# Two graph layers on one core: first stage begun with one tile instead of four, the other three summed at its end

**Trace summary.** How to read it: one execution, slowest core, us unless ns; L and a number is a source line. 1 busy time by engine, 2 the same in 40 slices (tenths; PEclk the granted TensorE clock), 3 DMA queues, 4 the chain that set the end, 5 groups by cost and what they waited for, 6 DMA issues and landing times.

```text
span 605.1 us, 6464 instructions
## 1 busy us (share of the span) xinstructions
PE 544.7 (90%) x1952; PEld 348.4 (58%) x1952; DVE 414.0 (68%) x750; ACT 277.4 (46%) x489; POOL 100.0 (17%) x115
## 2 busy tenths in 40 slices
PE   0954396989999999999999999898999999999997
PEld 0321242444444444557777777676787787777875
DVE  2545767959694314237678888869777877877875
ACT  4254120200101011225667668777666666666663
POOL 0000000000000000004455656789000000000000
PEclk9978599898999999999999999999999999999999
DMA  8999989999396686810000000007999999999931
GB/s 352 399 425 398 420 299 413 391 371 381 132 345 201 216 292 219 312 62 1 1 2 1 1 1 1 2 1 227 357 356 358 385 345 376 359 356 381 359 134 35
DMA packets 62044, 146.19 MB, mean 242 GB/s; under 512 B 2480, under 2 KB 8768, under 8 KB 59456
## 3 DMA queue, kind: packets, MB, share of 16 engines
q1 hardware_dynamic: 56944, 142.61, 63.8%
q10 hardware_dynamic: 5072, 3.23, 1.8%
HBM read 143.74 MB, written 2.10 MB: 241 GB/s over the span
## 4 chain that ended last, share of the span: by engine, by line
PE 75%; DVE 8%; DMA 8%; SPq 5%; ACT 2%; issue 2%; DVEq 0%; ACTq 0%
PE ps L949 22%; PE ps L1013 18%; PE ps L1019 10%; DMA slots<-adj_t 5%; SPq L341 4%; PE ps L1049 4%; PE ps L998 4%; PE ps L941 4%; PE ps L943 4%; PE ps L942 4%; DMA slots<-adj 3%; DVE accs L842 2%; DVE adj_lo L852 1%; PE ps L1005 1%; PE ps L936 1%
## 5 line engine op out<-in xcount | busy, mean ns | idle before, releaser
L852 DVE TENSOR_TENSOR adj_lo<-units,adj_hi 128x2048 fp32r<-128x2048 f32 x64 | 149.1, 2333 | 37.0 <-ACT adj_hi L576 37.0
L576 ACT ACTIVATE adj_hi<-units 128x2048 fp32r<-128x2048 f32 x64 | 122.8, 1922 | 61.8 <-PE ps L1019 61.8
L949 PE MATMUL ps<-strips,feat 128*128 128x512 f32 x248 | 117.5, 620 | 24.1 <-ACT feat L478 24.1
L1013 PE MATMUL ps<-adj_hi,mixed_hi 128*128 128x512 f32 x256 | 101.4, 396 | 1.2 <-ACT adj_hi L576 1.2
L949 PEld LDWEIGHTS ps<-strips,feat 128*128 128x128 f32 x248 | 49.7, 202 | 89.3 <-issue 77.3
L1013 PE MATMUL ps<-adj_hi,mixed_lo 128*128 128x512 f32 x256 | 99.9, 390 | 0.0
L430 POOL TENSOR_TENSOR accs<-accs,prods 128x512 f32<-128x512 f32 x32 | 45.4, 1418 | 318.0 <-DVE accs L842 317.7
L565 ACT ACTIVATE prods<-ps,node 128x128 f32<-128x128 f32 x256 | 69.7, 385 | 33.1 <-PE ps L943 25.6
L949 PE MATMUL ps<-slots,feat 128*128 128x512 f32 x144 | 72.2, 637 | 7.5 <-ACT feat L478 7.5
L1019 PE MATMUL ps<-adj_lo,mixed_hi 128*128 128x512 f32 x256 | 70.8, 398 | 1.3 <-DVE adj_lo L852 1.3
L720 DVE TENSOR_TENSOR part<-part,strips 128x3072 f32<-128x3072 f32 (+6 forms) x27 | 60.3, 2232 | 12.6 <-DMA strips<-adj_t 11.0
(11 more groups left out here) (103 smaller groups left out, 520.9 us busy)
## 6 DMA issues: line engine op xcount, KB each, us to landing
units<-adj_t SPq DMA_DIRECT2D x64, 1024.0 KB, 7.0
slots<-adj_t SPq DMA_DIRECT2D x25, 1024.0 KB, 13.1
slots<-adj SPq DMA_DIRECT2D x5, 2048.0 KB, 18.0
strips<-adj_t SPq DMA_DIRECT2D x4, 1792.0 KB, 16.8
strips<-adj_t SPq DMA_DIRECT2D x4, 1536.0 KB, 16.0
strips<-adj_t SPq DMA_DIRECT2D x4, 1280.0 KB, 14.5
strips<-adj_t SPq DMA_DIRECT2D x4, 1024.0 KB, 9.5
strips<-adj_t SPq DMA_DIRECT2D x8, 512.0 KB, 4.3
```

The costliest lines, as they stand in the source:

```text
L576: nc.scalar.activation(adj_hi[u % 2][:, :], unit[u], ACT.Copy).then_inc(s_hi, 1)
L852: nc.vector.tensor_tensor(adj_lo[u % 2][:, :], unit[u], adj_hi[u % 2][:, :].bitcast(F32), ALU.subtract).then_inc(s_lo, 1)
L949: ins = nc.tensor.matmul(total[c][:, :], feat[:, k, :], chunk_of(k, c), start=k == 0, stop=False)
L1013: nc.tensor.matmul(out_bank[h][:, :], m, adj_hi[u % 2][:, j * CH:(j + 1) * CH], start=False, stop=False)
```

**Starting point.**

| What | Value |
|---|---|
| profiled execution | 606.84 us, span 605.1 us |
| PE busy | 544.7 us (90%) |
| DVE busy | 414.0 us (68%) |
| ACT busy | 277.4 us (46%) |
| DMA moved | 146.19 MB, mean 242 GB/s |
| ACT copy of 128x2048 (L576), mean | 1922 ns |
| load of 1024 KB into slots from adj_t, issue to landing | 13.1 us median |
| load of 512 KB of strip, issue to landing | 4.3 us median |

**Computes.**

```python
# x: 4096 x 128, adj: 4096 x 4096 (not symmetric), all float32
def gnn0(input, adj, W):
    d = jnp.sum(adj, axis=1) ** (-0.5)             # row sums of adj
    A = adj * d[:, None] * d[None, :]
    return (A @ input) @ W.T

def gnn1(h, adj, W1, W2, b):                       # W1 128x16, W2 16x128x128
    node = h @ W1
    x = jnp.einsum('nk,nkf->nf', node, jnp.einsum('nc,kcf->nkf', h, W2))
    return relu(adj @ x + node @ b)

x = x + gnn0(relu(layernorm(x)), adj, W)
x = x + gnn1(relu(layernorm(x)), adj, W1, W2, b)
```

**Change tried.** Place 0 is now tile 31 alone. Places 1 to 7 are tiles 0 to 27 as before, and tiles 28 to 30 become place 8, run by the code that closed the seven chunks. Their natural rows are loaded in six halves of 1 MB through two slots, and their seven chunks of `adj_t` as "last rows". The far part of every place now reaches to column 3968, so that places 4 to 7 have one too; the ring of early strips has 19 chunks, not 22, and the other 3 hold far parts 4 and 5. The eighth chunk's units are loaded in another order, and later.

```diff
+def place_of(k):
+    return (k + 3) // 4
+def begin(p):
+    return 4 * p - 3 if p > 0 else 0
...
+FAR_SLOT = {1: 4, 2: 3, 3: 3, 6: 6, 7: 6}
+LAST_SLOT = [7, 10, 6, 8, 3, 0, 11]
+HALF_SLOT = [1, 2]
+X_LOTS = [(31, 32), (0, 16), (16, 31)]
+LAST_UNITS = [1, 2, 4, 5, 7, 6, 3, 0]
...
-    TR, LR = 22, 12
+    TR, LR = 19, 12
...
+    LB = begin(NC)          # 29
+    REST = T - LB           # 3
...
+        def far_from(q):
+            return min(q + E, NM) * CH
         def far_width(q):
-            return (NC - 1 - (q + E)) * CH
+            return (T - 1) * P - far_from(q)
...
+            def load_last_rows(chunks):
+                a = tile_of(LB) * P
+                for c in chunks:
+                    sp.dma_start(slots[:, LAST_SLOT[c], 0:REST * CH]..., adj_t[a:a + REST * P, c * CH:(c + 1) * CH]...)
+            def load_half(i):
+                a, b_ = (tile_of(LB) + i // 2) * P, (i % 2) * UJ * CH
+                sp.dma_start(half_of(i), adj[a:a + P, b_:b_ + UJ * CH]).then_inc(s_half[i % 2], 16)
...
             load_x(0)
-            for k in range(G):
-                load_natural(k)
-                load_strip(k)
-                if k == 1:
-                    load_x(1)
+            sp.dma_start(slot_run(0, 2), adj[tile_of(0) * P:(tile_of(0) + 1) * P, :]).then_inc(s_nat, 16)
+            load_strip(0)
+            load_x(1)
             load_far(1)
             load_panel(1)
-            load_strips(G, 2 * G - 1)
-            sp.wait_ge(s_natsum, 2 * G)
+            load_strips(begin(1), begin(2) - 1)
+            sp.wait_ge(s_natsum, far_summed(1))
             load_far(2)
-            load_strip(2 * G - 1)
+            load_strip(begin(2) - 1)
             load_panel(2)
-            load_strips(2 * G, 3 * G)
-            sp.wait_ge(s_natsum, 3 * G)
+            load_strips(begin(2), begin(3))
+            sp.wait_ge(s_natsum, far_summed(2))
             load_far(3)
+            sp.wait_ge(s_step, begin(2))
             load_panel(3)
-            load_strips(3 * G, 4 * G)
-            sp.wait_ge(s_natsum, 4 * G)
+            load_strips(begin(3), begin(4))
+            sp.wait_ge(s_natsum, far_summed(3))
             for q in range(4, NC):
-                sp.wait_ge(s_step, (q - 1) * G)
+                if q == 5 or q == 7:
+                    sp.wait_ge(s_natsum, far_summed(q - 1))
+                sp.wait_ge(s_step, begin(q - 1))
+                load_far(q)
                 load_panel(q)
                 if q == 4:
                     load_x(2)
-                if q < NM:
-                    load_strips(q * G, (q + 1) * G)
-                else:
-                    load_last_rows()
-                load_last_units(q - 1)
-            sp.wait_ge(s_step, NM * G)
-            load_last_units(NM)
-            sp.wait_ge(s_done, NM - E - 1)
-            load_last_units(NC)
+                load_strips(begin(q), begin(q + 1))
+            load_last_rows(range(2))
+            sp.wait_ge(s_natsum, far_summed(NM))
+            load_last_rows([2])
+            for i in range(2 * REST):
+                if i >= 2:
+                    sp.wait_ge(s_natsum, half_summed(i - 2))
+                load_half(i)
+            sp.wait_ge(s_step, begin(NM))
+            load_last_rows(range(3, NM))
+            sp.wait_ge(s_natsum, half_summed(2 * REST - 1))
+            load_unit(1, NM * CH)
+            load_unit(2, NM * CH)
+            sp.wait_ge(s_step, LB)
+            load_unit(4, NM * CH)
+            load_unit(5, NM * CH)
+            for u, c in ((7, 0), (6, 2), (3, 4), (0, 5)):
+                sp.wait_ge(s_done, c + 1)
+                load_unit(u, NM * CH)
...
+            for i in range(2 * REST):            # ScalarE
+                act.wait_ge(s_half[i % 2], 16 * (i // 2 + 1))
+                nc.scalar.activation(half_of(i), half_of(i), ACT.Copy,
+                                     accum_out=natsum[:, NC + i % 2, i // 2:i // 2 + 1]).then_inc(s_natsum, 1)
+            roots(NC, REST)
...
-            for k in range(NM * G):              # TensorE
+            for k in range(LB):
...
             pe.wait_ge(s_feat, T)
-            pe.wait_ge(s_last_rows, 16 * (NM - E - 1))
+            pe.wait_ge(s_last_rows, 16 * NM)
             for c in range(NM):
-                for k in range(NM * G, T):
+                for k in range(LB, T):
```

More of the change, by code:

```diff
@@ L24, in wait, with tile_of, index_of @@
         eng.wait_ge(self.sem, self.base + self.n)
+def tile_of(k):
+    return (k - 1) % 32
+def index_of(t):
+    return (t + 1) % 32
+def place_of(k):
+    return (k + 3) // 4
+def begin(p):
+    return 4 * p - 3 if p > 0 else 0
 def group_at(p):
-    return 7 if p == 0 else p - 1
+    return p - 1
 UNIT_SLOT = {(1, 1): 8, (2, 1): 9, (3, 1): 10, (4, 1): 11,
              (2, 2): 12, (3, 2): 0, (4, 2): 1, (5, 2): 2,
[6 rows of a table removed]
-FAR_SLOT = {1: 4, 2: 3, 3: 4}
-X_LOTS = [(28, 32), (0, 16), (16, 28)]
-LAST_UNITS = [(1, 5), (5, 5), (3, 7), (4, 7), (7, 7), (0, 8), (2, 8), (6, 8)]
[5 rows of a table added]
+FAR_SLOT = {1: 4, 2: 3, 3: 3, 6: 6, 7: 6}
[3 more added lines that the diff above has]
+LAST_UNITS = [1, 2, 4, 5, 7, 6, 3, 0]
 E = 3
@@ L75, in two_graph_layers @@
     NM = NC - 1
-    LATE = (E + 2) * G
+    LATE = begin(E + 2)
+    LB = begin(NC)
+    REST = T - LB
     assert F == P and NC == 8 and NU == 8 and G == UJ
@@ L99, in two_graph_layers @@
         ln = sb("ln", [P, T, 2])
-        natsum = sb("natsum", [P, 4, G])
-        rows = sb("rows", [P, T])
-        root = sb("root", [P, T])
+        natsum = sb("natsum", [P, NC + 2, G])
+        rows = sb("rows", [P, NC + 1, G])
+        root = sb("root", [P, NC + 1, G])
         dnew = sb("dnew", [P, G])
@@ L131, in two_graph_layers @@
         with ExitStack() as early:
-            strips = alloc(early, "strips", [P, TR, CH])
+            strips = alloc(early, "strips", [P, TR + 3, CH])
         prods = sb("prods", [P, G, 2 * KQ * F])
@@ L146, in two_graph_layers @@
         adj_lo1 = sb("adj_lo1", [P, UJ * CH], F32R)
-        assert K * F == UJ * CH and TR * CH == G * 2 * KQ * F + G * KQ * F + 2 * CH + 2 * K * F
+        assert K * F == UJ * CH and (TR + 3) * CH == G * 2 * KQ * F + G * KQ * F + 2 * CH + 2 * K * F
         assert LR * CH == G * 2 * KQ * F + G * KQ * F
@@ L180, in two_graph_layers @@
         s_w = sem("weights_landed")
-        s_nat = [sem(f"natural_landed{i}") for i in range(2)]
-        s_far = [sem(f"far_landed{i}") for i in range(3)]
+        s_nat = sem("natural_landed")
+        s_half = [sem(f"natural_half_landed{i}") for i in range(2)]
+        s_far = [sem(f"far_landed{i}") for i in range(NM)]
         s_panel = [[sem(f"panel_landed{h}{i}") for i in range(E + 1)] for h in range(2)]
@@ L242, in at @@
             return buf[:, bass.ds(start, size)]
-        def tile_of(k):
-            return G * group_at(k // G) + k % G
         def panel_places(q):
-            return range(q, min(q + E, NC - 1) + 1)
+            return range(q, min(q + E, NM) + 1)
         def strip_runs(k):
-            p = k // G
-            if p == NM:
+            p = place_of(k)
+            if p == NC:
                 return []
@@ L275, in chunk_of @@
         def chunk_of(k, c):
-            p, q = k // G, c + 1
-            if (p, q) in UNIT_SLOT:
-                return slots[:, UNIT_SLOT[p, q], (k % G) * CH:(k % G + 1) * CH]
+            p, q = place_of(k), c + 1
+            t = k - begin(p)
+            if p == NC or (p, q) in UNIT_SLOT:
+                home = LAST_SLOT[c] if p == NC else UNIT_SLOT[p, q]
+                return slots[:, home, t * CH:(t + 1) * CH]
             slot = strip_base(k)
@@ L300, in slot_run, with far_part, half_of, far_summed @@
             return slots[:, first:first + n, :].rearrange("p s i -> p (s i)")
-        def natural(k):
-            return slot_run(2 * (k % 2), 2)
+        def far_from(q):
+            return min(q + E, NM) * CH
         def far_width(q):
-            return (NC - 1 - (q + E)) * CH
+            return (T - 1) * P - far_from(q)
+        def far_part(q):
+            n = G * far_width(q)
+            if q in FAR_SLOT:
+                return slot_run(FAR_SLOT[q], -(-n // (UJ * CH)))[:, 0:n]
+            return strips[:, TR:TR + 3, :].rearrange("p c i -> p (c i)")
         def far_of(q, t):
             n = far_width(q)
-            return slot_run(FAR_SLOT[q], NC - 1 - (q + E))[:, t * n:(t + 1) * n]
+            return far_part(q)[:, t * n:(t + 1) * n]
+        def half_of(i):
+            return slot_run(HALF_SLOT[i % 2], 1)
+        def far_summed(q):
+            return 1 + q * G
+        def half_summed(i):
+            return far_summed(NM) + i + 1
         @block.sync
         def _(sp):
[L314 to L318, removed]
             def load_strip(k):
@@ L323, in load_strip @@
                     sp.wait_ge(s_step, used)
-                    sp.wait_ge(s_strip_added, min(used, G * NM))
+                    sp.wait_ge(s_strip_added, min(used, begin(NM)))
```

(93 more changed lines are left out.)

**Predicted.** First stage bound by loads until about 130 us, then by TensorE; an earlier start, then new load waits, put the eighth chunk near 274 us for 264.67: +9 us, taken as 8, giving 611 us (602 to 617, 8 in 10).

**After the run.** The kernel now needs 4.0% more time.

| | before | after |
|---|---|---|
| median | 603.38 us | 629.18 us |
| ratio | | 1.0403 (95% interval 1.0345 to 1.0462) |
| profiled execution, span | 606.84 us, 605.1 us | 627.89 us, 626.1 us |
| DMA moved | 146.19 MB | 151.69 MB |
| PE busy | 544.7 us | 547.8 us |

The change made the kernel 4% slower, about 24 us by the ratio. The two profiled spans differ by 21.0 us, somewhat less than the medians, because the execution of before that was profiled took 3.5 us more than its median.

The account below looks back on a forecast made before the run.

Parts of the forecast that it names:

- a wait of about 14 us: Before the last place: loads need about 38 us after step 25, TensorE has 24.1 us of work, so it idles.
- the hand-over of two slots to ScalarE: End of first stage: halves going two at a time through ScalarE, 1.9 us each, stretch 31 us of loading to about 38.
- The early gain: Start of first stage: place 1 near 44 us, 28 us earlier; place 3 near 114 us, 135.64 before.
- these 28: Place 1: 28 us earlier start, near 44 us for 72.1, with 13 MB instead of 24 MB loaded by its panel.
- Places 3 to 6: Middle of first stage: they take 26.8 + 3 x 24.9 us from near 114 us, so step 25 ends near 215.
- The sum: End of first stage: eighth chunk begins near 274 us for 264.67, nothing later changes; +9 us, taken as 8.

**Why the prediction was right in its direction and wrong in its size.**

The forecast was 611 us, 8 us slower, within 602 to 617. The kernel took 629.18 us for 603.38: slower, but by three times as much, and outside the range.

**Main cause, forecast and shown.** The kernel became slower mainly because the loads for the new last place (12.6 MB with the strip ahead of them) stand in the queue behind the last strip of place 7, whose buffer is free only after step 25 (the end of place 6), and can't land within place 7's 24.0 us of matmuls. The forecast was a landing 38 us after that step and a wait of about 14 us; measured were 38.4 and 14.52 us. With the same bytes but the six natural halves put ahead of that strip in the queue (four went out during place 6, two just behind it), and two of them summed ahead of place 7, the wait was 1.41 us and the kernel took 613.07 us, 1.0113 of the kernel before for 1.0403: 15 us by the traces and some 17 by the ratios, of the 24. How the 38.4 us divide between the bytes (31 us at 404 GB/s, an estimate) and the hand-over of two slots to ScalarE, as the forecast had it, no run separates. The Trainium skill (DMA: Bandwidth & Descriptors, Anatomy of one DMA — SWDGE (gpsimd) path) says that a semaphore wait is served by the issuing sequencer before dispatch, and that the DMA engines only consume their queues. The trace agrees for SyncE's queue: the issues behind the strip came from 223.67 us on, right behind step 25's end at 223.27.

**Clock behind that wait, missed.** The last place was charged at full clock, 20.3 us. It took 23.2: the granted clock was 0.59 in the idle stretch and 0.50 in the first 4 us of the last place, whose first 12 instructions took 8.09 us where the next took 5.15. The term was mis-sized by 2.9 us. With the wait gone (the halves ahead of the strip, four of them summed ahead of place 7) the last place took 20.25 us. The Trainium skill (TensorE: Matmul & The Clock Gate, HAM oscillation — how this bites in real kernels) says that a wait for data between pieces of work lets the clock fall to half, so that the next piece starts at the lower level; the trace agrees, with these numbers.

**The early gain, near in number, half right in its reason.** Place 1 was expected near 44 us and started at 44.93. The prediction says that only 18 us of these 28 can stay; it is the other way round, as its own sum has it: 18 us are owed for the three tiles at the stage's end, and only what exceeds them can stay. Place 3 was expected near 114 us, held back by strip 8 and by panel 3 behind it in the queue, and started at 116.00 for 135.64. That it came so near is in part luck: the panel was to land near 106 us and place 3 to start 8 us behind it, but the panel landed at 102.5 and place 3 started 13.5 us behind it, as VectorE had six of the seven additions of the panel's units still to do. With strip 8 merely issued behind the panel the kernel took 628.19 us and place 3 started at 116.07: VectorE adds strip 8 before it looks at the panel, and waited 12.68 us for it. With VectorE's order changed as well, on top of the earlier halves, place 3 started at 108.46 us and the kernel took 605.27, 0.9983 of the kernel before. That is the second cause, about 8 us. No run changed VectorE's order alone.

**Places 3 to 6, the largest miss.** They were put at 26.8 + 3 x 24.9 = 101.5 us, as in the kernel before, where they ran without a wait (and took 102.8 us). They took 107.3 us: the term left out a wait. TensorE waited 3.11 us for panel 6's column sum, and the 56 instructions behind it took 25.84 us for 24.14. Panel 6 can't go out before place 4 has ended at 168.3 us. By the chain it landed at 187.1 us; ahead of it in the queue stand three strips, the first of which waits for the same step, and the new far part 6. No run took these loads away from it, so that reason is argued from the trace only.

**The sum.** The stage was to end 9 us late, of which 8 were taken; it ended 20.3 us late. The 11 us between are 2 at place 3, 6 in places 3 to 6, 3 of clock and half a microsecond in the wait. Of the 5.5 us between 20.3 and the medians' 25.8, 4.75 lie between executions (the profiled one of before took 606.84 us against its median of 603.38, and the one after 627.89 against 629.18) and 0.7 behind the start of the eighth chunk. So the mechanism at the stage's end, the main cause, was forecast; the terms that failed are those of places 3 to 6 and of the clock.

**Why an early start of 27 us is worth so little even when mended.** In the run with all the edits (the halves ahead of place 7's last strip, strip 8 behind panel 3, VectorE in the same order; 605.27 us), place 3 starts 27.2 us earlier than before; 18.1 of that are the three tiles still owed, places 3 to 6 take 108.7 us (108.46 to 217.19) for 102.8, with a wait of 3.81 us for panel 6's column sum among them, and what follows takes 1 us more, so the eighth chunk begins at 262.51 us for 264.67.

**What to carry to other kernels.**

Work put off to the end of a stage carries its loads along: add up the bytes that stand in the queue behind the last buffer to come free, and compare them with the work that is left to hide them. When a load is moved ahead of another in the queue, look whether the engine that reads both takes them in the new order, or the wait only changes places; and when reductions are moved ahead on an engine, whether something sooner stands behind them. A wait of TensorE is worth more than its length, by the clock behind it.

**What the runs showed that had not been expected.**

Even a short wait of TensorE was followed by slower matmuls, and the loss grew far less than the wait. Behind 3.11 us of idle time 56 instructions took 25.84 us, 1.7 more than the same 56 took without a wait, and as long behind 2.64, 3.50 and 3.81 us in three other runs, but 26.98 us behind 3.87 us in a third. Behind 14.52 us the loss was 2.9 us; behind 0.82 and 1.41 us it was 0.24 us (5.39 for 5.15).

The executions of one and the same kernel lie up to 1% apart, and by and large the longer ones have the lower mean granted clock: in the last session the kernel before took 602.98 us at 0.974 and 609.05 at 0.963.
